# Two gated cross-attention blocks on Trainium2: logit and rank products move to the values' PSUM bank, and the loop body is shifted by one head

## The chip, the cores and the metric

The kernel runs on 1 core of one Trainium2 chip. What is measured is the device time of one execution of the whole program, in microseconds. An execution with the profiler on gave the trace; its own time is given beside its span below. TensorE is called PE here, VectorE DVE, ScalarE ACT, GpSimd POOL and the queue of SyncE SP.

## The reference

The program computes two layers over 16 sequences of 256 tokens with 512 features. Each layer is a gated cross-attention to a context of 256 tokens and a gated feed-forward. The change touches the first attention alone, and the part of it that prepares the routing of the experts:

```python
q = (text_hidden @ Wq).reshape(B, T_text, N_HEADS, HEAD_DIM)      # 16 heads of 128
k = (vision_tokens @ Wk)...; v = (vision_tokens @ Wv)...          # 8 heads, each for two of q
attn = softmax(q k^T / sqrt(HEAD_DIM)); out = (attn @ v) @ Wo
...
router_input = x * rsqrt(mean(x^2) + 1e-6) * root_size * router_scale
logits = router_input @ router_logits                              # 8 experts, the best 2 are used
```

The tokens are then sorted by expert. The place of a token in the list of its expert is the number of earlier tokens that chose the same expert: its rank.

## The kernel before, in words

`gated_cross_attention_and_route` works in two halves: eight of the sixteen heads for all 16 batches (batches 0 to 15 in the code), then the other eight for all of them (16 to 31). A half's projection is added to x by way of HBM. In the second half a batch that is finished is also normed, its router logits, its two best experts and the places of its tokens are computed, and its rows are written to the sorted list by indirect DMAs of POOL.

Products with 32-bit precision are made of three matmuls over a high and a low part: ACT copies the high part out of PSUM, DVE subtracts it to get the low part (`low`, L707), and PE multiplies high by high, high by low and low by high (`three`, L421 to L423).

All five engines run the same numbered steps (`all_steps`, L282), a step for each head and batch, 8 steps for a batch and 16 for a frame of two batches. What falls due in which step stands in `WHEN` (L232): an entry n with batch bb is due in step 8 bb + n. In step u the program order of PE (L529) is: the query product of head u+1, the scores of head u, the values of head u-4 (attention times v, into the bank `avb`), the projection of head u-5 (bank `ob`), then what is shared by a batch: `k0`, `k1`, `v0`, `v1` in steps 4 to 7 of each eight, the transposes of the normed x (`x0`, `x1` in steps 2 and 3 in the first half, `r0`, `r1` in steps 0 and 1 in the second), the logits `lg` (step 2, second half), the ranks `rk` (step 6, second half), and last the transposes of the probabilities of head u-2 into `ptb` (`turn_p`). DVE (L834) makes in this order `pt_lo`, the low part of the query, the row maxima, the reciprocals, `ot_lo` from `avb`, then the output `out` (step 4), the low parts of what is shared, and the chain of the routing: `rstat` 5, `rlink` 6, `rxn` 7, `scale_logits` 2, `top` 3, `hot_of` 4, `take_ranks` 6, `place` 7, `share_of` 1.

Query, k, v, x, `r`, `lg` and `rk` products take turns in two PSUM banks `pj0` and `pj1` (the ring). `number` (L260) gives each its turn in the order of issue; `wait_room` (L409) makes PE wait until the product two turns back has been taken out: by DVE's low part (`pj_lod`), for `r0` and `r1` by ACT's copy (`rt_done`), for `lg` and `rk` by DVE (`lg_taken`, `rk_taken`).

The steps are written out or looped by `all_steps`: steps -9 to 4 are straight code, then a hardware loop of seven passes over the 16 steps from 5 (`AHEAD`) to 20, two frames written out, a second loop of six passes, and the rest written out. Each engine has its own copy of the code, with its own branch at the end of a body (L286, L293). ACT also issues stores: the output in step 12, and in the steps of `FILL` and `FILL_LATER` a piece of the zeros with which `x_sorted` and `y_sorted` are filled, 42 pieces of 1792 KB each.

Of the kernel before, what the change touches and what calls it, by code (L numbers as in the profile page):

```python
# [11 lines left out]
P = 128  # L12
# [55 lines left out]
def gated_cross_attention_and_route(nc, x_in, x_half, x_out, xt_rows, ctx_rows, x_sorted, y_sorted, tile_table, weights, slots, listed, ctx_t, mask, gate, wq, wk, wv, wo,  # L68
# [13 lines left out]
    with ExitStack() as ctx:  # L82
# [89 lines left out]
        rt_done, lg_taken, rk_taken = sem("rt_done"), sem("lg_taken"), sem("rk_taken")  # L172
# [25 lines left out]
        FILL, FILL_LATER = (6, 8, 10, 14, 16, 18), (6, 8, 10, 12, 14, 16, 18)  # L198
        FILL_ROWS = SLOTS // (len(FILL) * (B // 2 - 1))
# [36 lines left out]
        ROUTED = ("r0", "r1", "lg", "rk")  # L236
        ONLY = {"load_x": (2, B), "load_ctx": (1, B), "ctx": (0, B), "keep_ctx": (0, B), "ctx_back": (B, TURNS), "load_res": (1, TURNS), "load_xt": (B, TURNS), "keep_xt": (0, B),
                "stats": (0, B), "xn": (0, B), "x0": (0, B), "x1": (0, B)}
        FIRST, AHEAD = -9, 5
# [42 lines left out]
        def all_steps(eng, step):  # L282
            half = B // 2
            for u in range(FIRST, AHEAD):
                step((0, 0, 0), u)
            with eng.Fori(0, half - 1) as i:  # L286
                for u in range(AHEAD, AHEAD + PAIR):
                    step((i, 0, half - 2), u)
            for u in range(AHEAD, AHEAD + PAIR):
                step((half - 1, half - 1, half - 1), u)  # L290
            for u in range(AHEAD, AHEAD + PAIR):
                step((half, half, half), u)
            with eng.Fori(half + 1, 2 * half - 1) as i:  # L293
# [26 lines left out]
        def item_psum(f, bb, use):  # L320
            b = room(f, bb, use)[:]
            if use in ("x0", "x1", "k0", "k1", "r0", "r1"):
                return b.rearrange("p (a s) -> p a s", a=2)
            if use in ("lg", "rk"):
                return b[:, 0:QT * E].rearrange("p (t e) -> p t e", e=E)
            return b if use in ("v0", "v1") else b[:, 0:S]

# [90 lines left out]
        def _(pe):  # L418
# [6 lines left out]
            def wait_room(f, bb, use):  # L425
                if not same(f, lambda k: number[2 * k + bb, use] >= 2):
                    return
                last_use = lambda k: uses[number[2 * k + bb, use] - 2]
                kind = same(f, lambda k: last_use(k)[1] if last_use(k)[1] in ROUTED else None)
                if kind is None:  # L430
                    pe.wait_ge(pj_lod, at(f, lambda k: split_number[last_use(k)] + 1))
                elif kind in ("r0", "r1"):
                    pe.wait_ge(rt_done, at(f, lambda k: 2 * (last_use(k)[0] - B) + int(kind[1]) + 1))
                else:
                    pe.wait_ge({"lg": lg_taken, "rk": rk_taken}[kind], at(f, lambda k: last_use(k)[0] - B + 1))
# [64 lines left out]
            def values(f, u):  # L500
# [5 lines left out]
                pe.wait_ge(ot_lod, count(f, u, 1))  # L506
# [29 lines left out]
            def logits_of(f, bb):  # L536
# [3 lines left out]
                wait_room(f, bb, "lg")  # L540
                out = item_psum(f, bb, "lg")
                for t in range(QT):
                    for c in range(FC):
                        mm = nc.tensor.matmul(out[:, t], xt1[:, c, t * P:(t + 1) * P], wr[:, c], start=(c == 0), stop=(c == FC - 1))
                mm.then_inc(pj_ready, 1)

            def ranks(f, bb):
                pe.wait_ge(run_link, at(f, lambda k: RUN_LINKS * (2 * k + bb - B) + 1))
                wait_room(f, bb, "rk")
                out = item_psum(f, bb, "rk")  # L550
                nc.tensor.matmul(out, before, picked, start=True, stop=False)
                nc.tensor.matmul(out, ones, run[:, 0:QT], start=False, stop=True).then_inc(pj_ready, 1)
# [3 lines left out]
            def step(f, u):  # L556
                if head(f, u + 1):
                    query(f, u + 1)
                if head(f, u):
                    scores(f, u)  # L560
                if head(f, u - 4):
# [23 lines left out]
        def _(act):  # L585
# [26 lines left out]
            def step(f, u):  # L612
# [32 lines left out]
                for to, first, steps in ((x_sorted, 0, FILL), (y_sorted, B // 2 + 1, FILL_LATER)):  # L645
# [17 lines left out]
        def _(pool):  # L663
# [5 lines left out]
            def step(f, u):  # L669
# [22 lines left out]
                for t in range(QT):  # L692
                    for bb in due(f, u, f"list{t}"):
                        if t == 0:
                            pool.wait_ge(filled, 16 * len(FILL) * (B // 2 - 1))
# [9 lines left out]
        def _(dve):  # L705
# [61 lines left out]
            def scale_logits(f, bb):  # L767
                dve.wait_ge(pj_ready, made(f, bb, "lg"))
                dve.nop(nofuse=True)
                r2 = roots1[:, bb % 2, 2:4].unsqueeze(2).to_broadcast([P, QT, E])  # L770
                V.tensor_tensor(logits, item_psum(f, bb, "lg"), r2, ALU.mult).then_inc(lg_taken, 1)
# [37 lines left out]
            def take_ranks(f, bb):  # L809
                dve.wait_ge(pj_ready, made(f, bb, "rk"))  # L810
                dve.nop(nofuse=True)
                V.tensor_tensor(rank, item_psum(f, bb, "rk"), list_start.unsqueeze(1).to_broadcast([P, QT, E]), ALU.add).then_inc(rk_taken, 1)
# [21 lines left out]
            def step(f, u):  # L834
# [75 lines left out]
                for bb in due(f, u, "lg"):  # L910
                    scale_logits(f, bb)
                for bb in due(f, u, "rk"):
                    take_ranks(f, bb)
                for bb in due(f, u, "top"):
                    top(f, bb)
                for bb in due(f, u, "hot"):
                    hot_of(f, bb)
                for bb in due(f, u, "share"):
                    share_of(f, bb)
                for bb in due(f, u, "place"):  # L920
                    place(f, bb)
# [1365 lines left out]
```

## Time and profile before

| | us |
|---|---|
| median of 3 runs | 3895.44 |
| lowest and highest | 3892.19, 3897.93 |
| the profiled execution | 3893.17 |
| its span | 3891.4 |
| PE busy in the span | 3609.7 (93%) |
| DVE busy | 2287.1 (59%) |
| ACT busy | 1838.1 (47%) |
| POOL busy | 1541.7 (40%) |

The first attention takes the first 1530 us or so, the experts follow, then the second attention and the feed-forward. Busy time counts instructions that work on data; waits, register operations and branches are not in it. A wait is put down to what released it, and "issue" is time in which an engine waited for nothing that the profile shows.

### The profile page before, as it was taken

The page shows a single profiled execution, that of the slowest core. Times are in us where ns is not written, and L with a number is a line of the kernel's source. Part 1 is how long each engine was busy: PE and PEld are TensorE (multiplying, and loading weights), DVE is VectorE, ACT ScalarE, POOL GpSimd, SP SyncE. Part 2 cuts the span into 40 slices and gives each one's busy share as a digit, 9 for nine tenths or more (in the row PEclk, how much of TensorE's full clock was granted, in tenths as well). Part 3 has the DMA queues.
Part 4 walks back from the last instruction along what each step waited for, and adds up shares of the span by engine and source line. Part 5 has one row for each costly group of instructions (what it writes and reads, how often), then busy time and mean ns, then how long its engine had stood idle before and what let it go on. Part 6 is the DMA issues. An engine that isn't in the chain of part 4 may idle for free. (4 is left out here: it accounts for less than half of the span.)

```text
span 3891.4 us, 70414 instructions
## 1 busy us (share of the span) xinstructions
PE 3609.7 (93%) x23276; PEld 3119.7 (80%) x23276; DVE 2287.1 (59%) x5703; ACT 1838.1 (47%) x4718; POOL 1541.7 (40%) x1517
## 2 busy tenths in 40 slices
PE   8999999999999995999999947998899779999999
PEld 7999999998888895999999935666666457777777
DVE  6666666566666664766767657888888342222221
ACT  5445545544444442555555515777777532222222
POOL 3333333534343343665656535666666320000000
PEclk9999999999999997999999978999999789999999
DMA  6555555325555543566666641111111030000000
GB/s 216 189 201 207 210 205 193 109 103 208 204 204 206 204 161 137 221 231 236 231 236 238 232 162 45 51 56 56 53 55 38 19 110 22 22 22 22 22 22 22
DMA packets 225060, 523.42 MB, mean 135 GB/s; under 512 B 12401, under 2 KB 25202, under 8 KB 220290
## 3 DMA queue, kind: packets, MB, share of 16 engines
q1 hardware_dynamic: 118402, 297.01, 21.5%
q10 hardware_dynamic: 96224, 190.92, 13.3%
q0 software_dynamic: 10272, 33.63, 2.6%
q8 instruction: 64, 1.05, 0.1%
q14 instruction: 98, 0.80, 0.1%
HBM read 270.39 MB, written 251.13 MB: 134 GB/s over the span
## 5 line engine op out<-in xcount | busy, mean ns | idle before, releaser
L674 POOL TENSOR_SCALAR a_prob<-a_prob,a_rinv 128x256 f32<-128x256 f32 x512 | 472.6, 934 | 866.6 <-DVE a_rinv L857 866.6
L621 ACT ACTIVATE a_prob<-a_prob,a_low_bias 128x256 f32<-128x256 f32 x512 | 256.5, 502 | 449.7 <-DVE a_low_bias L848 449.7
L1175 DVE TENSOR_TENSOR e_w_lo<-e_w_raw,e_w_hi 128x1024 fp32r<-128x1024 f32 (+1 forms) x316 | 381.7, 1249 | 42.6 <-ACT e_w_hi L1133 42.4
L2141 DVE TENSOR_TENSOR f_h_lo<-f_h_f,f_h_hi 128x512 fp32r<-128x512 f32 x128 | 92.1, 720 | 459.7 <-ACT f_h_hi L2117 459.7
L1081 PE MATMUL e_gb<-e_xt_hi,e_w_hi 128*128 128x256 f32 x1248 | 355.3, 285 | 5.8 <-DVE e_xt_lo L1175 5.8
L1082 PE MATMUL e_gb<-e_xt_lo,e_w_hi 128*128 128x256 f32 x1248 | 355.1, 284 | 0.0
L1083 PE MATMUL e_gb<-e_xt_hi,e_w_lo 128*128 128x256 f32 x1248 | 355.0, 284 | 0.0
L1065 POOL TENSOR_TENSOR e_act_hi<-e_act_f,e_zeros 128x256 fp32r<-128x256 f32 x156 | 233.8, 1499 | 281.7 <-DVE e_act_f L1195 281.7
L421 PE MATMUL a_pj<-a_xt,a_wq_hi 128*128 128x256 f32 x1024 | 312.5, 305 | 15.8 <-DVE a_v_lo L707 14.6
L2115 ACT ACTIVATE f_h_f<-f_hb,f_b_sb 128x512 f32<-128x512 f32 x128 | 88.2, 689 | 487.4 <-PE f_hb L2040 427.6
L423 PE MATMUL a_pj<-a_xt,a_wq_lo 128*128 128x256 f32 x1024 | 291.5, 285 | 0.0
L422 PE MATMUL a_pj<-a_xt,a_wq_hi 128*128 128x256 f32 x1024 | 291.2, 284 | 0.0
L707 DVE TENSOR_TENSOR a_ot_lo<-a_avb,a_ot_hi 128x256 fp32r<-128x256 f32 x256 | 108.7, 425 | 285.6 <-ACT a_ot_hi L626 285.6
L1728 POOL TENSOR_TENSOR d_prob<-d_prob,d_rinv 128x480 f32<-128x480 f32 x256 | 261.9, 1043 | 0.0
L1081 PEld LDWEIGHTS e_gb<-e_xt_hi,e_w_hi 128*128 128x128 f32 x1248 | 241.5, 193 | 7.8 <-issue 4.6
L1082 PEld LDWEIGHTS e_gb<-e_xt_lo,e_w_hi 128*128 128x128 f32 x1248 | 241.6, 194 | 1.4
L1083 PEld LDWEIGHTS e_gb<-e_xt_hi,e_w_lo 128*128 128x128 f32 x1248 | 241.4, 193 | 0.0
L1620 ACT ACTIVATE d_prob<-d_sc,d_nmax 128x240 f32<-128x240 f32 x512 | 233.9, 472 | 1.8 <-issue 1.8
L707 DVE TENSOR_TENSOR a_pt_lo<-a_ptb,a_pt_hi 128x512 fp32r<-128x512 f32 x256 | 175.5, 685 | 66.1 <-ACT a_pt_hi L615 43.5
L421 PEld LDWEIGHTS a_pj<-a_xt,a_wq_hi 128*128 128x128 f32 x1024 | 196.9, 192 | 19.7 <-issue 16.8
L1627 ACT COPY d_pt<-d_ptb 128x512 f32<-128x512 f32 x256 | 151.2, 591 | 124.7 <-PE d_ptb L1529 124.1
L2038 PE MATMUL f_ob<-f_w_hi,f_h_hi 128*128 128x512 f32 x512 | 203.6, 398 | 6.0 <-DVE f_h_lo L2141 6.0
(343 smaller groups left out, 11271.1 us busy)
## 6 DMA issues: line engine op xcount, KB each, us to landing
e_w_raw<-in_w_gate SPq DMA_DIRECT2D x41, 2048.0 KB, 7.9
x_sorted<-a_blank ACTq DMA_DIRECT2D x42, 1792.0 KB
y_sorted<-a_blank ACTq DMA_DIRECT2D x42, 1792.0 KB
e_w_raw<-in_w_out SPq DMA_DIRECT2D x41, 1024.0 KB, 5.3
e_xg<-x_sorted SPq DMA_DIRECT2D x41, 512.0 KB, 8.4
y_sorted<-e_y_sb SPq DMA_DIRECT2D x39, 512.0 KB, 2.8
xt_rows<-a_xt SPq DMA_DIRECT2D x16, 1024.0 KB, 4.8
a_xt<-xt_rows SPq DMA_DIRECT2D x16, 1024.0 KB, 5.0
```

Source lines behind the costliest of these rows:

```text
L421: nc.tensor.matmul(out, a_hi, b_hi, start=start, stop=False)
L422: nc.tensor.matmul(out, a_hi, b_lo, start=False, stop=False)
L423: return nc.tensor.matmul(out, a_lo, b_hi, start=False, stop=stop)
L621: e = nc.scalar.activation(prob[:, u % 4, t], prob[:, u % 4, t], ACT.Exp, bias=low_bias[:, u % 2, t:t + 1], scale=-1.0, accum_out=rsum[:, ...
L674: p = nc.gpsimd.tensor_scalar(prob[:, u % 4, t], prob[:, u % 4, t], rinv[:, u % 2, t:t + 1], None, ALU.mult)
L707: return nc.vector.tensor_tensor(out, raw_in, hi.bitcast(F32), ALU.subtract)
L1081: nc.tensor.matmul(out, a_hi, b_hi, start=start, stop=False)
L1082: nc.tensor.matmul(out, a_hi, b_lo, start=False, stop=False)
L1083: return nc.tensor.matmul(out, a_lo, b_hi, start=False, stop=stop)
L1175: return nc.vector.tensor_tensor(out, raw, hi.bitcast(F32), ALU.subtract)
L1620: e = nc.scalar.activation(p[:, j, t, DCA:], s[:, j, t * S + DCA:(t + 1) * S], ACT.Exp, bias=nmax[:, n % 2, 1, 2 * j + t:2 * j + t + 1], a ...
L1728: T(p[:, j, :, DCA:], p[:, j, :, DCA:], r[:, 1, 2 * j:2 * j + 2].unsqueeze(2).to_broadcast([P, 2, S - DCA]), ALU.mult).then_inc(p_done, 1)
```

## The change

The logits and the ranks no longer take turns in the ring. They are written to the columns of the bank `avb` behind the 256 that the values use (`lg_out`, `rk_out`), with semaphores of their own (`lg_ready`, `rk_ready`). Since a bank is not written by PE while another engine reads it, PE issues them ahead of the values of their step and behind the wait for `ot_lo`, and DVE reads them behind the wait for `ot_hi` and ahead of `ot_lo`. The ring has 14 products for a batch instead of 16. A loop body starts at step 4 instead of 5, the first frame is written out, so that the first loop has six passes, and the pieces of the fill are issued in other steps, seven in each of six frames. `place` is written ahead of `share_of`.

```diff
-        FILL, FILL_LATER = (6, 8, 10, 14, 16, 18), (6, 8, 10, 12, 14, 16, 18)
-        FILL_ROWS = SLOTS // (len(FILL) * (B // 2 - 1))
+        FILL, FILL_LATER = (5, 6, 7, 9, 11, 14, 15), (5, 6, 7, 9, 11, 14, 15)
+        FILL_ROWS = SLOTS // (len(FILL) * (B // 2 - 2))
...
-        ROUTED = ("r0", "r1", "lg", "rk")
+        ROUTED = ("r0", "r1")
...
-        FIRST, AHEAD = -9, 5
+        FIRST, AHEAD = -9, 4
...
-            for u in range(FIRST, AHEAD):
+            for u in range(FIRST, AHEAD + PAIR):
                 step((0, 0, 0), u)
-            with eng.Fori(0, half - 1) as i:
+            with eng.Fori(1, half - 1) as i:
                 for u in range(AHEAD, AHEAD + PAIR):
-                    step((i, 0, half - 2), u)
+                    step((i, 1, half - 2), u)
...
+        lg_out, rk_out = (avb[:, S + n * QT * E:S + (n + 1) * QT * E].rearrange("p (t e) -> p t e", e=E) for n in range(2))
...
                 pe.wait_ge(pt_lod, count(f, u, 2))
                 if h == 0:
                     pe.wait_ge(pj_lod, split_made(f, bb, "v1"))
-                pe.wait_ge(ot_lod, count(f, u, 1))
...
-                wait_room(f, bb, "lg")
-                out = item_psum(f, bb, "lg")
                 for t in range(QT):
                     for c in range(FC):
-                        mm = nc.tensor.matmul(out[:, t], xt1[:, c, t * P:(t + 1) * P], wr[:, c], start=(c == 0), stop=(c == FC - 1))
-                mm.then_inc(pj_ready, 1)
+                        mm = nc.tensor.matmul(lg_out[:, t], xt1[:, c, t * P:(t + 1) * P], wr[:, c], start=(c == 0), stop=(c == FC - 1))
+                mm.then_inc(lg_ready, 1)
...
-                wait_room(f, bb, "rk")
-                out = item_psum(f, bb, "rk")
-                nc.tensor.matmul(out, before, picked, start=True, stop=False)
-                nc.tensor.matmul(out, ones, run[:, 0:QT], start=False, stop=True).then_inc(pj_ready, 1)
+                nc.tensor.matmul(rk_out, before, picked, start=True, stop=False)
+                nc.tensor.matmul(rk_out, ones, run[:, 0:QT], start=False, stop=True).then_inc(rk_ready, 1)
...
                     scores(f, u)
+                if head(f, u - 4):
+                    pe.wait_ge(ot_lod, count(f, u, -3))
+                elif due(f, u, "lg") or due(f, u, "rk"):
+                    pe.wait_ge(ot_lod, TURNS * HEADS + 1)
+                for bb in due(f, u, "lg"):
+                    logits_of(f, bb)
+                for bb in due(f, u, "rk"):
+                    ranks(f, bb)
                 if head(f, u - 4):
                     values(f, u - 4)
...
-                for bb in due(f, u, "lg"):
-                    logits_of(f, bb)
-                for bb in due(f, u, "rk"):
-                    ranks(f, bb)
                 if head(f, u - 2):
                     turn_p(f, u - 2)
...
-                dve.wait_ge(pj_ready, made(f, bb, "lg"))
+                dve.wait_ge(lg_ready, turn(f, bb, 1 - B))
...
                 if head(f, u - 4):
                     dve.wait_ge(ot_hid, count(f, u, -3))
+                for bb in due(f, u, "lg"):
+                    scale_logits(f, bb)
+                for bb in due(f, u, "rk"):
+                    take_ranks(f, bb)
+                if head(f, u - 4):
                     low(ot_lo[:, (u - 4) % 2], avb[:, 0:S], ot_hi[:, (u - 4) % 2]).then_inc(ot_lod, 1)
```

## Rows read from the trace of the kernel before

**Rows 1.** Busy time by window: start:end, length, PE, PEld, DVE, ACT, POOL, PEclk, DMA, GB/s
```profile
226.27:314.11 87.84, 87.84 (x635) 82.24 (x634) 56.22 (x178) 43.55 (x127) 31.68 (x34) 1.00 0.56 203
1038.27:1137.23 98.96, 94.64 (x675) 88.36 (x674) 59.90 (x229) 42.28 (x126) 39.41 (x42) 0.98 0.56 204
```
**Rows 2.** Waits of PE from 850 to 1500 us: total, times, longest
```profile
PE a_pj L421 <- DVE a_v_lo L707: 14.6, 13, 1.9
PE a_ptb L497 <- DVE a_pt_lo L707: 9.3, 6, 1.7
```
**Rows 3.** Timeline of PE, a rank step: start, length, what, idle before
```profile
1082.25 0.36 PE L421 MATMUL a_pj<-a_xt,a_wq_hi 128*128 128x256 f32 x1
...
1088.37 0.36 PE L421 MATMUL a_pj<-a_xt,a_wq_hi 128*128 128x256 f32 x1
...
1094.06 0.29 PE L551 MATMUL a_pj<-a_xn 128*128 128x16 f32 x2
...
1094.43 0.64 PE L497 MATMUL a_ptb<-a_ident,a_prob 128*128 128x128 f32 x4
1095.71 0.38 PE L421 MATMUL a_pj<-a_xt,a_wq_hi 128*128 128x256 f32 x1 [0.64 <-DVE a_v_lo L707]
...
1101.77 0.36 PE L421 MATMUL a_pj<-a_xt,a_wq_hi 128*128 128x256 f32 x1
```
**Rows 4.** Timeline of PE about the first and a later jump
```profile
932.86 0.36 PE L421 MATMUL a_pj<-a_xt,a_wq_hi 128*128 128x256 f32 x1
...
955.84 0.36 PE L421 MATMUL a_pj<-a_xt,a_wq_hi 128*128 128x256 f32 x1
...
1129.23 0.36 PE L421 MATMUL a_pj<-a_xt,a_wq_hi 128*128 128x256 f32 x1
...
1136.85 0.63 PE L497 MATMUL a_ptb<-a_ident,a_prob 128*128 128x128 f32 x4 [1.70 <-DVE a_pt_lo L707]
...
1146.17 0.52 PE L421 MATMUL a_pj<-a_xt,a_wq_hi 128*128 128x256 f32 x1 [1.92 <-DVE a_v_lo L707]
...
1153.75 0.36 PE L421 MATMUL a_pj<-a_xt,a_wq_hi 128*128 128x256 f32 x1
```
**Rows 5.** Busy time by window, behind the jump at 1037
```profile
1048.00:1050.00 2.00, 2.00 (x11) 2.00 (x11) 1.01 (x4) 0.00 (x0) 0.00 (x0) 0.50 1.03 384
```
**Rows 6.** Timeline of DVE about the jump at 1132
```profile
1124.02 0.69 DVE L707 TENSOR_TENSOR a_pt_lo<-a_ptb,a_pt_hi 128x512 fp32r<-128x512 f32 x1
1125.23 0.42 DVE L707 TENSOR_TENSOR a_q_lo<-a_pj,a_q_hi 128x256 fp32r<-128x256 f32 x1 [0.52 <-ACT a_q_hi L610]
...
1131.62 0.17 DVE L794 TENSOR_TENSOR a_xn<-a_xn 128x8 f32<-128x8 f32 x1
1136.01 0.69 DVE L707 TENSOR_TENSOR a_pt_lo<-a_ptb,a_pt_hi 128x512 fp32r<-128x512 f32 x1 [4.22 <-issue]
```
**Rows 7.** Timeline of DVE behind a jump of the first half
```profile
226.89 0.69 DVE L707 TENSOR_TENSOR a_pt_lo<-a_ptb,a_pt_hi 128x512 fp32r<-128x512 f32 x1 [0.88 <-ACT a_pt_hi L615]
```
**Rows 8.** DMA queues, 1038.27:1137.23 and 1133:1136.2 (packets, MB, share); branches of L293
```profile
q14 instruction: 5, 0.04, 0.1%
...
q14 instruction: 1, 0.01, 0.6%
...
L293 DVEq COMPARE_BRANCH  x6: 56/63/68, 935.4 to 1428.6; - x6
```
**Rows 9.** Timeline of ACT and PE, a step with logits
```profile
1111.86 0.59 ACT L633 COPY a_w_raw<-a_pj 128x512 f32<-128x512 f32 x1
...
1114.25 0.28 PE L421 MATMUL a_avb<-a_pt_hi,a_v_hi 128*128 128x256 f32 x1
...
1116.35 1.85 PE L544 MATMUL a_pj<-a_xn,a_w_raw 128*128 128x8 f32 x16
```
**Rows 10.** Timeline of SP and DVE, first half: load and use of x
```profile
221.31 0.41 SPq L336 DMA_DIRECT2D a_x_sb<-in_x  x1
...
244.12 1.27 DVE L876 BATCH_NORM_STATS2 a_stats<-a_x_sb 128x6 f32<-128x512 f32 x2
```

More of the change, by code:

```diff
@@ L171, in gated_cross_attention_and_route @@
         rstat_link, rroot_done, xn1_done = sem("rstat_link"), sem("rroot_done"), sem("xn1_done")
-        rt_done, lg_taken, rk_taken = sem("rt_done"), sem("lg_taken"), sem("rk_taken")
+        rt_done, lg_taken, rk_taken, lg_ready, rk_ready = sem("rt_done"), sem("lg_taken"), sem("rk_taken"), sem("lg_ready"), sem("rk_ready")
         top_link, gap_done, odds_done, picked_done, share_link, place_link, pos_done, run_link = (
@@ L323, in item_psum @@
                 return b.rearrange("p (a s) -> p a s", a=2)
-            if use in ("lg", "rk"):
-                return b[:, 0:QT * E].rearrange("p (t e) -> p t e", e=E)
             return b if use in ("v0", "v1") else b[:, 0:S]
+        lg_out, rk_out = (avb[:, S + n * QT * E:S + (n + 1) * QT * E].rearrange("p (t e) -> p t e", e=E) for n in range(2))
         block = ctx.enter_context(nc.Block())
@@ L431, in wait_room @@
                     pe.wait_ge(pj_lod, at(f, lambda k: split_number[last_use(k)] + 1))
-                elif kind in ("r0", "r1"):
+                else:
                     pe.wait_ge(rt_done, at(f, lambda k: 2 * (last_use(k)[0] - B) + int(kind[1]) + 1))
-                else:
-                    pe.wait_ge({"lg": lg_taken, "rk": rk_taken}[kind], at(f, lambda k: last_use(k)[0] - B + 1))
             def shared(f, bb, use):
@@ L644, in step @@
                     split(n)
-                for to, first, steps in ((x_sorted, 0, FILL), (y_sorted, B // 2 + 1, FILL_LATER)):
+                for to, first, steps in ((x_sorted, 1, FILL), (y_sorted, B // 2 + 1, FILL_LATER)):
                     if f[1] == first and f[2] > first and u in steps:
@@ L694, in step @@
                         if t == 0:
-                            pool.wait_ge(filled, 16 * len(FILL) * (B // 2 - 1))
+                            pool.wait_ge(filled, 16 * len(FILL) * (B // 2 - 2))
                             pool.wait_ge(pos_done, turn(f, bb, 1 - B))
@@ L767, in scale_logits @@
             def scale_logits(f, bb):
-                dve.wait_ge(pj_ready, made(f, bb, "lg"))
+                dve.wait_ge(lg_ready, turn(f, bb, 1 - B))
                 dve.nop(nofuse=True)
                 r2 = roots1[:, bb % 2, 2:4].unsqueeze(2).to_broadcast([P, QT, E])
-                V.tensor_tensor(logits, item_psum(f, bb, "lg"), r2, ALU.mult).then_inc(lg_taken, 1)
+                V.tensor_tensor(logits, lg_out, r2, ALU.mult).then_inc(lg_taken, 1)
             def top(f, bb):
@@ L809, in take_ranks @@
             def take_ranks(f, bb):
-                dve.wait_ge(pj_ready, made(f, bb, "rk"))
+                dve.wait_ge(rk_ready, turn(f, bb, 1 - B))
                 dve.nop(nofuse=True)
-                V.tensor_tensor(rank, item_psum(f, bb, "rk"), list_start.unsqueeze(1).to_broadcast([P, QT, E]), ALU.add).then_inc(rk_taken, 1)
+                V.tensor_tensor(rank, rk_out, list_start.unsqueeze(1).to_broadcast([P, QT, E]), ALU.add).then_inc(rk_taken, 1)
                 V.tensor_tensor(run[:, 0], run[:, 1], picked[:, 1], ALU.add).then_inc(run_link, 1)
@@ L909, in step @@
                     rxn(f, bb)
[L910 to L913, printed above, removed]
                 for bb in due(f, u, "top"):
@@ L917, in step @@
                     hot_of(f, bb)
+                for bb in due(f, u, "place"):
+                    place(f, bb)
                 for bb in due(f, u, "share"):
                     share_of(f, bb)
-                for bb in due(f, u, "place"):
-                    place(f, bb)
             all_steps(dve, step)
```

## The prediction

> **What bounds the kernel now.** I read the profile from the whole to the stage, then to one frame, then to one wait. The page's row of slices says that TensorE (PE) is busy nearly everywhere, so time can only come from its idle stretches. The windows show where they are: a frame (two batches, 16 steps) of the first attention's first half has PE busy for all of its 87.84 us, a frame of the second half takes 98.96 us with 94.64 busy, and the granted clock is 0.98 there against 1.00 [rows 1]. All that the change touches in the first half is thus beside a PE that never waits; the second half has the room. The waits of PE there are of two families: 13 waits of a query product for `v_lo`, 14.6 us, and 6 of the transposes for `pt_lo`, 9.3 us [rows 2].
>
> In the timeline the first family sits behind the rank products. The step that ends with them runs from the query at 1088.37 to the next at 1095.71, 7.34 us, with PE idle for 0.64 before the second [rows 3]. The reason is in the ring of two banks: the values' half `v0` takes one bank, `rk` the other, and the next query wants `v0`'s bank although DVE has just begun to split it. Without the wait the step would be a value step (1095.71 to 1101.77, 6.06 us) plus the rank products (1094.06 to 1094.43, 0.37): 6.43. So each such place costs 7.34 - 6.43 = 0.91.
>
> The second family, and the large members of the first, sit at the seam where the second loop jumps back (it makes five jumps, in front of step 5 of a frame). Three steps there, 1129.23 to 1153.75, take 24.52 us [rows 4]; the same three away from a jump would take 6.11 (the k step, as 1082.25 to 1088.37) + 6.43 + 6.06 = 18.60. So a jump costs 5.92. The rows name the parts: 1.70 idle for `pt_lo`, 1.92 for `v_lo`, and behind that the granted clock at 0.50, the 1.2 GHz level, in a window of 2 us in which PE never pauses [rows 5]. In the first of the five passes the clock stayed up: 932.86 to 955.84 is 22.98, a cost of 4.38.
>
> Why is `pt_lo` late? DVE ends its step-4 work with L794 at 1131.79 and begins `pt_lo` at 1136.01; its idle 4.22 us is put down to nothing but "issue" [rows 6]. At the same jump in the first half, DVE waits 0.88 us, for ACT [rows 7]. The DMA view tells the two loops apart: in a second-half frame the instruction queue q14 moves 5 packets, 0.04 MB, so 8 KB each; one of them lies in the stall, and the jump is the branch at L293 [rows 8]. The first-half frame's list has only the two data queues (q10, q1) and no instruction queue. DVE fetches its code anew at each jump of the second loop and not of the first.
>
> **Part 1: logits and ranks leave the ring.** Removed: the ring slots `lg` and `rk`, and with `rk` the wait for `v_lo`, since the next query then takes the bank of the query before. Of the 13 places 8 are away from a jump (16 batches; 5 are at a jump, the last three have no query behind them): 8 x 0.91 = 7.3 us. What is late next? In that step `pt_lo` is done some 2.7 us before its transposes, and later DVE work waits for PE's products, so it moves forward with them. I take 0.
>
> Added: PE waits for `ot_lo` ahead of the logits and ranks instead of ahead of the values, the same count a little earlier in time. Moved: 1.85 us of logit products and 0.37 of ranks stand ahead of the values and the projection. They need ACT's second copy of x, 1111.86 to 1112.45, and PE arrives at 1114.25, 1.8 us later [rows 9]: no wait. Queued behind are the values, then ACT's `ot_hi`, DVE's scaling, one short operation, and `ot_lo`, which the projection of the next step wants some 3 us on. Cost 0, cover 1.8 us. Only in the drain, where PE waits for DVE and ACT anyway, do these logits precede the values of head 254: between 0 and 1.85; I take 0.5, as most of it only changes places with the logits behind the projection.
>
> **Part 2: the body starts at step 4.** If the stall stayed 4.22 us, it would come after step 3. DVE starts `pt_lo` of step 4 at 1124.02; its run to 1131.79 holds 0.5 to 0.6 us of slack (0.52 for ACT at 1125.23 [rows 6]). Moved 4.2 later and with the slack used up, `pt_lo` of step 5 would start at 1135.4 instead of 1136.01: PE would still wait about 1.05 instead of 1.70, and about 0.35 more in tenths ahead of the transposes of step 4, the values and the ranks; the 1.92 goes with the ring and, with no long idle, so does the low clock. A jump would cost 1.4 instead of 5.9.
>
> **Part 3: first frame unrolled.** This moves code, and I think it decides more than the step does. I numbered DVE's records in order from its first (waits, register operations and branches too), each loop body once. The first body is 261 instructions at positions 86 to 346, the second 406 at 744 to 1149 (the branches of the second: six, first and last in [rows 8]). The 8 KB packets come when DVE passes the middle of a block of 128: at positions 63, 203, 330, 451, 574, 703, 840, 968, 1091 (64 past a multiple of 128, give or take 11), each bringing the next block. The second body lies in blocks 5 to 8 and passes 1088, the middle of block 8, so block 9 is fetched; at the jump block 5 is gone. The first lies in blocks 0 to 2, passes 320 and has block 3 fetched: four blocks, and block 0 is still there. So four blocks stay, five do not, as I read it.
>
> Now the change. It adds steps 5 to 19 of frame 0 as straight code: 186 instructions (the steps of a body without register operations). It swaps step 116 (14) for step 148 (26) ahead of the second loop. The second body starts at 744 + 186 + 14 - 26 = 918, 22 past the block border at 896, and ends at 1323, 427 past it: under 448, the middle of its fourth block. No fifth block, no fetch, no stall. The margin is 21 instructions above and 22 below; I may be off by some 8 in register operations. The first body starts near 272 and needs three blocks. Then a jump costs what it costs in the first half: nothing. Gain 4.38 + 4 x 5.92 = 28.1.
>
> The Trainium skill (Runtime: NRT & Kernel Launch, Instruction fetch mechanics) says that the buffer is refilled in 16 KiB blocks of 256 instructions, that only two of them are held, and that a taken branch to a block outside these waits for a DMA. By that rule of the Trainium skill the second body spans three blocks before (512 to 1279) and after (768 to 1535), and the stall would stay, which is what the first rival below gives. The first loop, in two such blocks, agrees with that rule too; the 8 KB packets in the trace do not.
>
> The fills: 42 as before, now seven in each of six frames instead of six in each of seven, at steps 5, 6, 7, 9, 11, 14, 15. The load they could delay is `x_sb`: issued at 221.31, used by DVE at 244.12 [rows 10]; the fills come behind it. DMA share is 0.56 in a frame. Cost 0; cover some 17 us. The order of `place` and `share` changes nothing, as they never fall in one step.
>
> **The sum.** 7.3 + 28.1 - 0.5 = 34.9 us. The profiled execution took 3893.17 (span 3891.4), so it would be 3858.3; the median of the three runs is 2.3 above it: 3895.44 - 34.9 = 3860.5 us.
>
> **Rivals.**
> *The stall stays* (chance 0.25). The code that stays is less than four blocks, and the second body, as long as before, is fetched anew at each jump wherever it begins. For it: my limit rests on one loop that fits and one that doesn't. Against it: the positions of the packets. The gain is 7.3 + 28.1 - 5 x 1.4 - 0.5 = 27.9: 3867.5.
> *The waits only change their names* (0.07): DVE, not the ring, bounds the steps around the ranks, so PE waits for `pt_lo` or `q_lo` instead. Against it: DVE is busy 59.9 of 98.96 us [rows 1]. It would leave the jump's step-4 relief at most, about 5 us: 3890.
> *Slower* (0.04): the logits wait at PE, with the values, the projection and the transposes queued behind. It decides once ACT's copy lands over 1.8 us later than now; every microsecond beyond costs 16 of them (16 batches), so from 2.2 beyond the whole gain is gone, and at 3 beyond the time is 3860.5 + 48 = 3908.5. ACT's 42.28 busy us in a frame speak against it.
>
> **How the numbers follow.** The forecast, stall gone, has 0.64: 3860.5, its own range 3856 to 3865 (the clock elsewhere may shift by a window or two, the runs differ by 5.7 us). With the first rival the range is 3856 to 3872; what lies outside is the last two rivals and a miscount's tail. A measurement can tell about 0.2% (7.8 us) from no change. Faster by more: 0.64 + 0.25 + a little of the second rival, 0.90; within it 0.06; slower 0.04.
>
> **What would show it.** Right: no idle of a query for `v_lo`; q14 without packets within the second loop; no "issue" stall on DVE; second-half frames of 92.1 us (98.96 - 5.92 - 0.91) at clock 1.00; first-half frames at 87.84. Stall stays: five q14 packets a frame, 4.2 us of DVE issue ahead of step 4 and frames of 93.5. Wrong altogether: PE waits ahead of L544 or of the values, or idle time in the first half.

## The result and the profile after

The changed kernel takes 3876.55 us in the median of 6 runs (3873.48 to 3879.29); the kernel before took 3892.94 beside it (6 runs, 3891.99 to 3897.93). The ratio is 0.9959, 95% interval 0.9947 to 0.9970. It is faster, by 16.4 us (0.4%) where 34.9 were forecast, and 3876.55 lies above the upper end of the range (3872). The profiled execution took 3879.29 us (span 3877.4), 13.9 less than the profiled one of before.

In the first attention most of it came as forecast. The windows of the changed kernel, the same two frames as [rows 1]:

```profile
226.27:314.11 87.84, 87.84 (x635) 82.24 (x634) 56.32 (x179) 43.80 (x126) 31.62 (x34) 1.00 0.62 224
1031.07:1123.82 92.75, 92.75 (x675) 86.78 (x673) 59.05 (x229) 42.29 (x127) 39.29 (x42) 1.00 0.61 218
```

A frame of the second half went from 98.96 to 92.75 us, PE counts as busy for all of it and the clock is full. The view of PE's waits from 850 to 1440 us, which had the two families of [rows 2], is empty. A rank step is 6.50 us long instead of 7.34 (PE, as in [rows 3]):

```profile
1077.58 0.36 PE L421 MATMUL a_pj<-a_xt,a_wq_hi 128*128 128x256 f32 x1
...
1084.08 0.36 PE L421 MATMUL a_pj<-a_xt,a_wq_hi 128*128 128x256 f32 x1
```

DVE about the jump, which is now one step earlier (answers to [rows 6]), and the instruction queue in the second window (answers to [rows 8]):

```profile
1112.25 0.16 DVE L778 TENSOR_TENSOR a_xn<-a_xn 128x2 f32<-128x2 f32 x1
1115.25 0.69 DVE L704 TENSOR_TENSOR a_pt_lo<-a_ptb,a_pt_hi 128x512 fp32r<-128x512 f32 x1 [2.83 <-issue]
```
```profile
q14 instruction: 5, 0.04, 0.1%
```

So the stall did not go: DVE still fetches 5 packets a frame and idles 2.83 us at the jump. PE is hardly late for it: two steps behind the jump are 0.4 us longer together than elsewhere. The last query of the stage starts at 1445.45 us instead of 1476.25, 30.8 earlier. The second attention, whose code the change does not touch, works through 16 blocks of rows. It begins the first 29.5 us earlier (DVE's first L1821 at 2283.41; its counterpart, L1823 of the kernel before, at 2312.95), but the last only 14.0 us earlier (2979.50 and 2993.46). The span shows 14.0 as well: so nearly all that is missing, 15.6 us, is lost between the first and the last block of that stage. The windows from 2400 to 2950 us, before and then after:

```profile
2400.00:2950.00 550.00, 496.94 (x3439) 354.20 (x3440) 451.83 (x1056) 405.62 (x1301) 350.52 (x417) 0.98 0.17 53
```
```profile
2400.00:2950.00 550.00, 494.23 (x3327) 350.76 (x3327) 454.83 (x1022) 392.80 (x1259) 340.40 (x407) 0.95 0.17 52
```

In the same 550 us PE gets 3327 matmul records done instead of 3439, at a granted clock of 0.95 instead of 0.98. PE's waits in these windows, before and after:

```profile
PE d_pj L1499 <- DVE d_nrm L1856: 20.7, 12, 4.6
PE d_ptb L1529 <- ACT d_pt L1627: 16.1, 17, 2.2
```
```profile
PE d_pj L1497 <- DVE d_nrm L1854: 32.0, 12, 3.9
...
PE d_ptb L1527 <- ACT d_pt L1625: 5.7, 11, 0.5
```

One wait shrank by 10 us and another grew by 11. Both have one place in the pass of two blocks of rows (the loop at L1376). In the kernel before, ACT idles there at its jump:

```profile
2497.73 1.06 ACT L1640 ACTIVATE d_sq<-d_nrm 128x1024 f32<-128x1024 f32 x1 [2.72 <-issue]
```

In the changed kernel that idle time is gone, and so are ACT's packets: from 2450 to 2900 us q14 moves 26 packets before and none after. In its place a tiny operation of DVE takes 4.31 us, once a pass. DVE and then POOL, changed kernel:

```profile
2454.79 0.18 DVE L1892 RECIPROCAL d_rinv<-d_rsum 128x8 f32<-128x8 f32 x1
2454.97 0.25 DVE L1821 BATCH_NORM_AGGREGATE d_mv<-d_stats 128x2 f32<-128x6 f32 x2
2455.26 4.31 DVE L1385 TENSOR_SCALAR d_root<-d_mv 128x2 f32<-128x2 f32 x1
2459.48 0.21 DVE L1901 TENSOR_REDUCE d_nmax<-d_sc 128x4 f32<-128x64 f32 x1
```
```profile
2454.11 1.01 POOL L1693 DMA_INDIRECT d_y_sb<-y_sorted,d_slot_here  x1 [0.83 <-POOL d_slot_here L1683]
2455.14 0.31 POOL L1724 TENSOR_TENSOR d_prob<-d_prob,d_rinv 128x64 f32<-128x64 f32 x1
2455.39 1.93 POOL L1726 TENSOR_TENSOR d_prob<-d_prob,d_rinv 128x480 f32<-128x480 f32 x2
2457.28 1.04 POOL L1731 TENSOR_TENSOR d_nrm<-d_nrm,d_hrstd 128x512 f32<-128x512 f32 x1
2458.28 1.25 POOL L1737 TENSOR_TENSOR d_x_sb<-d_x,d_bo_sb 128x512 f32<-128x512 f32 x1
```

The same place before, DVE and then POOL:

```profile
2488.38 0.18 DVE L1894 RECIPROCAL d_rinv<-d_rsum 128x8 f32<-128x8 f32 x1
...
2488.84 0.17 DVE L1387 TENSOR_SCALAR d_root<-d_mv 128x2 f32<-128x2 f32 x1
```
```profile
2488.64 0.29 POOL L1726 TENSOR_TENSOR d_prob<-d_prob,d_rinv 128x64 f32<-128x64 f32 x1
```

DVE's operation starts 0.47 us behind its reciprocal in both (0.46 before). POOL starts 0.35 behind it after and 0.26 before. With these 0.09 us, DVE is held until POOL's five instructions in a row are through; without them it takes 0.17 us. The rows of POOL say where they come from: its gather L1693 ends at 2455.12, after the reciprocal has begun, and L1724 follows at once. The same split holds wherever this operation follows a reciprocal, in eleven of the traces (changed kernel, before, e1, e2, e4, e5, e6, e8, e9, e10, e12): in 109 places POOL starts 0.26 to 0.27 us behind the reciprocal and DVE takes 0.17, in 31 it starts 0.35 to 0.43 behind and DVE takes 4.31 to 4.40. POOL is thus ahead of DVE in both; it isn't simply the first to start that wins, and why 0.09 us decide is not shown. The Trainium skill (SBUF — State Buffer, Who interferes with whom) says that DVE and GpSimd share one pair of ports by an exclusive lock, and that `tensor_scalar` can be among the operations that take it. The hold agrees with that; here it outlasted a whole run of POOL's instructions, 4.31 us, and not only one.

### The profile page after: what moved, and what is told of

It reads as the page before. It is cut to its first block and busy times, and to the rows that moved or that the text cites. A ratio compares the mean times of both kernels' runs of the same rounds, so it can differ in the third digit from the quotient of the medians.

```text
span 3877.4 us, 70183 instructions
## 1 busy us (share of the span) xinstructions
PE 3617.4 (93%) x23276; PEld 3121.9 (81%) x23276; DVE 2296.4 (59%) x5703; ACT 1838.5 (47%) x4718; POOL 1536.2 (40%) x1517
## 5 line engine op out<-in xcount | busy, mean ns | idle before, releaser
L2036 PE MATMUL f_hb<-f_xt_hi,f_w_hi 128*128 128x512 f32 x512 | 205.4, 401 | 1.5 <-DVE f_xt_lo L2139 1.5
```

The source lines that it names most:

```text
L2036: nc.tensor.matmul(out, a_hi, b_hi, start=start, stop=False)
```

## The experiments

Unless it is said otherwise, the time expected and measured is the median, and the ratio is against the kernel before, run beside it.

**1. Only the ring (e4_ring).** The products in the values' bank, with the loops as before.

```diff
-        FIRST, AHEAD = -9, 4
+        FIRST, AHEAD = -9, 5
-            for u in range(FIRST, AHEAD + PAIR):
+            for u in range(FIRST, AHEAD):
-            with eng.Fori(1, half - 1) as i:
+            with eng.Fori(0, half - 1) as i:
```
(against the changed kernel; the fills as before)

> Only the first part of the change: logit and rank products in the values' bank, with the loops starting at step 5 from frame 0 and the old steps of the fills. Prediction's part 1: PE's waits for v_lo and the 0.91 us waits go in 8 places, 7.3 us; DVE's stall of 4.2 us at each jump and its 5.9 us stay; ACT's loop in the second attention stays where it was (four blocks), so nothing is lost there: 3893 - 7.3 = 3885.6 us. Rival (what the jump costs depends on the ring): up to 28 us more are gained here, 3860 us.

3876.59 us, ratio 0.9958 (0.9945 to 0.9971): 16 us, not 7.3. The last query starts at 1458.02, 18.2 us earlier than before. Away from the jump a rank step is 6.50 us instead of 7.34, as forecast. But the jump is cheaper too. The five heads about it take 32.01 us instead of 34.76; PE waits for `pt_lo` as before and no longer for `v_lo` behind it:

```profile
1129.76 0.63 PE L495 MATMUL a_ptb<-a_ident,a_prob 128*128 128x128 f32 x4 [1.68 <-DVE a_pt_lo L704]
...
1148.41 0.63 PE L495 MATMUL a_ptb<-a_ident,a_prob 128*128 128x128 f32 x4 [0.48 <-DVE a_pt_lo L704]
```

**2. Only the shift (e5_shift).** Loops from step 4, first frame in straight code, new fill steps; the ring as before.

```diff
-        FIRST, AHEAD = -9, 5
+        FIRST, AHEAD = -9, 4
-            with eng.Fori(0, half - 1) as i:
+            with eng.Fori(1, half - 1) as i:
```
(against the kernel before)

> Only the second part of the change: loops start at step 4, first frame in straight code, new steps of the fills; logit and rank products stay in the shared ring. The 0.91 us at the rank steps stay. If DVE's stall at the jump is hidden from step 4 on with the ring as it was, the five jumps give back some 4 to 5.5 us each, 20 to 26 us in the first attention; if the wait for v_lo in the rank step just behind the jump still meets it, less, down to 2.7 us a jump (what the two parts differ by: in the changed kernel a jump costs 2.7 us less than with the ring alone), 12 us. ACT's loop in the second attention lies as in the changed kernel (three blocks of 128, no fetches) and by theory A costs 14 us there: 3893 - (12 to 26) + 14 = 3881 to 3895 us. By rival B (the loss hangs on when the stage is entered) the sum is open by as much: 3867 to 3895 us.

3862.28 us, ratio 0.9917 (0.9903 to 0.9932): 14 us better than the whole change, outside of what either theory gave. In the first attention it gains 15.4 us (last query at 1460.86): 3.9 at each of three jumps (30.86 us for the five heads), 2.1 at the first and 2.4 at the last, less 0.8 for a later start of the first queries. One wait is left at a jump:

```profile
1138.54 0.38 PE L421 MATMUL a_pj<-a_xt,a_wq_hi 128*128 128x256 f32 x1 [1.74 <-DVE a_v_lo L707]
```

In the second attention its blocks of rows take 44.4 us each, L1385's counterpart is never held within the loop, and ACT fetches nothing, although ACT's loop lies within one place of where the changed kernel has it. So ACT's place cannot be what brings the hold by itself.

**3. The place of ACT's loop (e1, e2, e6, e8).** First with empty instructions on ACT:

```diff
             act.wait_ge(c_loaded, 16 * len(consts))
+            for _ in range(100):
+                act.nop(nofuse=True)
```
(e2: 20 of them, in the kernel before)

> The changed kernel with 100 empty instructions on ACT while it waits for the second attention's first weights, so that the body of ACT's loop there (307 instructions) starts 100 places later in its program and nothing else is touched. Theory A (the lost 14 us hang on where ACT's loop lies: with the body over four blocks of 128 ACT fetches at each jump, the phase of the pipeline is the old one and DVE's L1385 slips in ahead of POOL): fetches by ACT come back at each pass (5 packets a pass), the pass takes about 92.1 us instead of 95.8 us, the median goes from 3876.5 us to about 3862 us. Rival B (the loss comes from the way the stage is entered, earlier by 28.5 us and with another state of the clock): ACT's fetches come back too, the pass stays at 95.8 us, the median at 3876 us or some us above.

> The kernel before with 20 empty instructions at the same place, so that the body of ACT's loop touches three blocks of 128 instead of four. Theory A: ACT's fetches in this loop go (0 packets a pass), DVE's L1387 is held for 4.3 us once a pass by POOL's run, the pass grows from 92.1 to about 95.8 us, the median from 3893 us to about 3907 us. Rival B: fetches go and the pass stays at 92.1 us or falls by what ACT's 2.7 us stall cost, at most 2 us a pass: 3881 to 3893 us. Rival C (no blocks of 128 with four held): ACT's fetches stay as they are and so does the time.

3879.44 us, 0.9966 (0.9953 to 0.9979), and 3891.55 us, 0.9998 (0.9988 to 1.0007). The empty instructions never reached the program, so these are second measurements of the changed kernel and of the one before. They show that the hold of 4.3 us comes in every pass of one and in none of the other. Then with waits that are met long ago, which do take up places (two to an instruction):

```diff
+            for _ in range(200):
+                act.wait_ge(c_loaded, 16 * len(consts))
```
(e6, in the changed kernel; e8: 40 of them, in the kernel before)

> The changed kernel with 100 further semaphore instructions on ACT (waits that are met long ago) ahead of the second attention's work, so that its loop body lies at 1318 to 1624 of its program instead of 1218 to 1524 and touches four blocks of 128. This is what e1 was to test, whose empty instructions did not get into the program. Theory A: ACT fetches 5 packets a pass, the hold of DVE by POOL goes or comes less often, a pass of two blocks takes about 92.5 us instead of 95 us, the median is near 3862 us. Rival B: fetches come back, passes stay at 95 us or get longer by ACT's stall of 2.7 us, the median is 3876 to 3890 us.

> The kernel before with 20 further semaphore instructions on ACT ahead of the second attention's work: its loop body moves from 1080 to 1386 to 1100 to 1406 and touches three blocks of 128 instead of four (what e2 was to test). Theory A: ACT's fetches in the loop go, the hold of DVE's L1387 by POOL (4.3 us) comes once a pass, the pass of two blocks grows from 92.7 to about 95 us, the median from 3893 to about 3907 us. Rival B: fetches go, the hold doesn't come and the pass loses ACT's stall: 3880 to 3893 us. Rival C: ACT's fetches stay, the time too.

e6: 3891.23 us, 0.9993 (0.9983 to 1.0003). e8: 3878.75 us, 0.9959 (0.9945 to 0.9972). Both go against theory A. With ACT's body over four blocks of 128 the changed kernel is 13 us slower (0.0034 of 3894) and the hold stays; with the body over three the kernel before gains 16 us and no hold appears within its loop. From 2450 to 2900 us the instruction queue moves, first in e6 and then in e8:

```profile
q14 instruction: 26, 0.21, 0.2%
```
```profile
q14 instruction: 3, 0.02, 0.0%
```

The added waits also delay the start of the stage. What they do to the stage itself is told by the time from its first block of rows to its last (the first and last start of `d_mv` on DVE, L1821 in the changed kernel):

| kernel | ACT fetches in its loop | DVE held once a pass | first block of rows | last block of rows | between |
|---|---|---|---|---|---|
| e8 | no | no | 2317.78 | 2982.31 | 664.5 |
| e5 | no | no | 2297.27 | 2956.22 | 659.0 |
| before | yes | no | 2312.95 | 2993.46 | 680.5 |
| changed | no | yes | 2283.41 | 2979.50 | 696.1 |
| e6 | yes | yes | 2290.65 | 2986.66 | 696.0 |

What is shown: where nothing is held, ACT's fetch costs the second attention 16 us (before against e8), and the change took it away by moving the loop from 1080 to 1218. Beside the hold it costs nothing there: e6 takes as long as the changed kernel. Of what e6 loses, 7.2 us are the later start, behind 100 added instructions. The loss that hides the gain is larger than it looked, and it has another cause.

**4. The place of DVE's loop (e9, e10).** The shift alone and the whole change differ, in the second attention, by 4 places of DVE (2007 and 2003). Side by side, instruction by instruction, the two loops differ in a few waits and their order (about numbers 102 to 109 and 231), and then in number 237, at 2003 + 237 = 2240, 64 past a multiple of 128: a border at which packets come. It starts 0.14 us behind the one before it, which is longer too (0.22 us, 0.17 in e9). Changed kernel:

```profile
2539.26 0.20 DVE L1892 RECIPROCAL d_rinv<-d_rsum 128x8 f32<-128x8 f32 x1
2539.39 0.22 DVE L1901 TENSOR_REDUCE d_nmax<-d_sc 128x4 f32<-128x64 f32 x1
2539.53 1.15 DVE L1902 TENSOR_REDUCE d_nmax<-d_sc 128x4 f32<-128x960 f32 x1
...
2540.73 1.54 DVE L1805 SCALAR_TENSOR_TENSOR d_x<-d_y_sb,d_w_here,d_x 128x512 f32<-128x512 f32 x1
```

The test adds 4 places to the changed kernel, and 71 to the kernel before (which bring its number 237 onto such a border):

```diff
+            for _ in range(8):
+                dve.wait_ge(zeroed, 2)
             dve.wait_ge(zeroed, 2)
```
(e10: 142 of them)

> The changed kernel with 4 further semaphore instructions on DVE (waits met long ago) ahead of the second attention's work, so that DVE's loop body starts at 2007 of its program instead of 2003. Theory E (a block border of 128 lies at 64 modulo 128; in the changed kernel it falls on instruction 237 of the body, L1902, which starts 0.14 us behind L1901 there instead of 0.09 us; these 0.05 us let POOL take the port ahead of DVE's L1805, 1.54 instead of 0.74 us, and through it of L1385, 4.31 us, once a pass): both holds go, blocks take 44.4 and 44.4 us instead of 45.2 and 49.3 to 50.1 us, as with the shift alone, whose second attention was 37 us shorter; the median goes from 3876.5 to about 3840 us. Rival F (the rhythm is set by how the stage is entered): 45.2 and 49 to 50 us stay, 3876 us.

> The kernel before with 71 further semaphore instructions on DVE ahead of the second attention's work: the loop body starts at 1875 instead of 1804, so that the border falls on its instruction 237 as in the changed kernel. ACT's body stays in four blocks and goes on fetching. Theory E: the 0.14 us between L1903 and L1904, the hold of L1807 (1.5 us) and of L1387 (4.3 us, once a pass) appear; with ACT's fetches on top, as in e6 (45.2 and 48 to 50 us a block against 44.4 and 46.7 to 48.4), 2 to 3 us a pass and the same again where the last blocks lose it: 3905 to 3915 us. Rival F: 3893 us, at most some 4 us more for the added instructions.

e9: 3844.43 us, 0.9874 (0.9858 to 0.9890), 32 us faster than the changed kernel. e10: 3908.71 us, 1.0036 (1.0024 to 1.0048), slower than the kernel before. Both as theory E had them. The changed kernel and e9 enter the stage at the same time (2283.41 and 2283.74), so the start of the stage is not what differs; it takes 696.1 and 658.9 us from the first block of rows to the last, 37 us less (more than the 32 of the medians: the profiled execution of the changed kernel was its slowest, and e9 loses 1.6 us behind the last block). In e10, where ACT fetches too, the hold costs less: 699.8 us instead of 680.5, and 14.5 us in the medians. The same place in e9, DVE and then POOL, which is now the one that waits (2.46 us instead of 1.93):

```profile
2537.97 0.20 DVE L1894 RECIPROCAL d_rinv<-d_rsum 128x8 f32<-128x8 f32 x1
2538.09 0.17 DVE L1903 TENSOR_REDUCE d_nmax<-d_sc 128x4 f32<-128x64 f32 x1
2538.18 1.15 DVE L1904 TENSOR_REDUCE d_nmax<-d_sc 128x4 f32<-128x960 f32 x1
...
2539.38 0.74 DVE L1807 SCALAR_TENSOR_TENSOR d_x<-d_y_sb,d_w_here,d_x 128x512 f32<-128x512 f32 x1
```
```profile
2538.51 2.46 POOL L1726 TENSOR_TENSOR d_prob<-d_prob,d_rinv 128x480 f32<-128x480 f32 x2
```

What the tests show is that the place of DVE's code decides. That a border makes the instruction on it start late is not shown: in the kernel before the border 1984 falls on number 180, an operation of the same kind (L1904), which starts 0.09 us behind the one before it there as in all the others.

And e10, where both holds have come to the kernel before:

```profile
2579.23 1.52 DVE L1809 SCALAR_TENSOR_TENSOR d_x<-d_y_sb,d_w_here,d_x 128x512 f32<-128x512 f32 x1
...
2588.16 4.32 DVE L1387 TENSOR_SCALAR d_root<-d_mv 128x2 f32<-128x2 f32 x1
```

In e9's window PE is at full clock again:

```profile
2400.00:2950.00 550.00, 506.78 (x3574) 363.32 (x3575) 470.04 (x1096) 420.53 (x1349) 366.45 (x434) 1.00 0.17 54
```

**5. The held operation moved (e3, e7, e11).** The statistics' end and the first root step go ahead of the reciprocal that releases POOL.

```diff
                 links(i, u, 1)
+                for bb, in due(i, u, "stats"):
+                    aggregate(i, bb)
+                    links(i, u, 2)
                 if pair(i, u - 1):
...
                     V.reciprocal(rinv[:, n % 4], rsum[:, n % 4]).then_inc(r_done, 1)
-                for bb, in due(i, u, "stats"):
-                    aggregate(i, bb)
-                links(i, u, 2)
+                if not due(i, u, "stats"):
+                    links(i, u, 2)
```
(e3 and, with the 4 places of e9, e11: in the changed kernel; e7: in the kernel before)

> The changed kernel with the variance and the first step of the root (L1821, L1385) put ahead of the reciprocal that releases POOL, in the one step of each block that has them. Theory A (DVE's L1385 is held while POOL runs L1724, L1726, L1731 and L1737 back to back, and that is what delays L1901 to L1904, L1854 and so PE): L1385 takes 0.17 us, the 4.31 us row is gone, PE's wait for d_nrm falls from 3.88 to under 2 us, the half-clock stretches behind it go, the pass falls to about 92 us and the median to about 3862 us; a later operation of the root may be held instead, for at most 3 us, off the path. Rival D (the hold is a symptom; the clock or the scores are late for another reason): the pass stays near 95.8 us, the median at 3876 us.

> The kernel before with the same move of L1821 and L1385 ahead of the reciprocal as e3. In e3 a pass of two blocks fell from 95 to 87.4 us. If the hold of DVE's small operation is what separates the two kernels there, the passes of before (92.7 us) have little to gain: 3885 to 3893 us. If the order also shortens what before loses, the passes come to the 87.4 us of e3 plus what ACT's fetch stall costs (0 to 2.7 us each): 3860 to 3878 us.

> e9 and e3 together: DVE's body 4 places later and the first root step ahead of the reciprocal. e3 had blocks of 44.6 and 42.8 us; in its 44.6 us block the step with the border was 5.33 us long instead of 4.40 us (L1805 held). Theory E: that hold goes, both blocks take 42.8 to 43.7 us, 6 passes of 0.9 to 1.8 us less: 3822 to 3828 us. Rival F: as e3, 3833 us.

e3: 3832.98 us, 0.9841 (0.9828 to 0.9854), the lowest median of all, 43.6 us below the changed kernel's. e7: 3877.64 us, 0.9955 (0.9942 to 0.9969). e11: 3835.73 us, 0.9849 (0.9835 to 0.9862), not to be told from e3. In e3:

```profile
2457.49 0.17 DVE L1385 TENSOR_SCALAR d_root<-d_mv 128x2 f32<-128x2 f32 x1
2457.66 0.20 DVE L1895 RECIPROCAL d_rinv<-d_rsum 128x8 f32<-128x8 f32 x1
...
2459.26 0.89 DVE L1389 TENSOR_TENSOR d_root<-d_rstd 128x2 f32<-128x2 f32 x1
```

e3 beats what theory A gave by 29 us, since the move also helps where nothing is held: blocks take 44.6 and 42.8 us in turn, against 44.4 and 44.4 in e9. e7 shows the same in the kernel before (17.5 us), beside ACT's fetches. e3 keeps the hold of L1805 and e11 has lost it, with no gain: the hold that costs is that of L1385.

**6. A second loop in three blocks (e12_short_body).** To see whether the stall at the jump of the first attention is the fetch, in the kernel before. It leaves out the shares of the chosen experts and takes a constant for them, so that DVE also has less to do in each pass and the output is not that of the reference.

```diff
-                for bb in due(f, u, "share"):
-                    share_of(f, bb)
...
+            for _ in range(176):
+                dve.wait_ge(id_done, 16)
+            nc.vector.memset(weights[:], 0.25)
             all_steps(dve, step)
```

> The kernel before with a DVE loop body in the second half of the first attention that lies in three blocks of 128. For that the calculation of the shares (the weights of the chosen experts, L797 to L807, some 40 instructions a pass) is left out and the weights are a constant, so that the output isn't the reference's; 88 semaphore instructions ahead of DVE's steps put the body at 833 to 1192, and 15 in the second attention put its loop back where it was. Steps, ring, and the loop's start at step 5 are those of the kernel before. Theory E (blocks of 128 with borders at 64 modulo 128, three of them held through a loop; the stall at the jump is their fetch and nothing else): no packets of DVE's queue at the jumps, no idle time of 4.2 us put down to issue, and the jump steps fall from 8.00, 8.94, 7.58 to 6.11, 7.34, 6.07 us: 3.5 us at the first jump and 5.0 us at each of four, 23.5 us; some us may be lost at the start to the added instructions; the median goes from 3894 to 3871 us, up to 3876 us. Rival (the jump itself costs the time, or the blocks are larger): the stall stays, 3890 to 3897 us.

3878.97 us, 0.9957 (0.9943 to 0.9970). The steps about the jump, from 1128.70 on, are 6.11, 7.34 and 6.07 us, to the hundredth what was expected, and from 940 to 1230 us q14 has no packet. DVE and PE at the jump:

```profile
1131.60 0.69 DVE L707 TENSOR_TENSOR a_pt_lo<-a_ptb,a_pt_hi 128x512 fp32r<-128x512 f32 x1 [0.34 <-issue]
```
```profile
1142.15 0.38 PE L421 MATMUL a_pj<-a_xt,a_wq_hi 128*128 128x256 f32 x1 [0.64 <-DVE a_v_lo L707]
```

The idle time is 0.34 us instead of 4.22. The last query starts 15.5 us earlier than before although the 88 instructions cost 8.0 us at the start (the query of head 4 at 57.09 instead of 49.14): 23.5 us, as worked out. The steps away from the jumps are as long as before, so that DVE's smaller load is not what gains them.

## Why the prediction was right or wrong

**The bound.** Right: PE's idle time in the second half was the room, and now it is all used.

**Part 1, the ring.** The rank step came out at 6.50 us (6.43 forecast), 0.84 instead of 0.91 in 7 places and 0.76 in the eighth: 6.6 us for 7.3. Missed: the logit steps are 0.06 longer (6.49 against 6.43), 0.8 us in 14. The products ahead of the values make nobody wait, as said.

**Part 2, the body from step 4.** Too careful: a stall of 2.83 us that begins there costs 0.4 us (two steps behind the jump take 5.25 and 5.37 us instead of 5.12 and 5.13), where 1.4 us a jump had been worked out. The whole change takes 29.28 us for the five heads about a jump instead of 34.76. Each part alone gives some of it (ring 2.75, shift 3.9), both together 5.5: they hide partly the same wait, which the prediction had booked to the jump alone.

**Part 3, no fetch.** Wrong, and it mattered little for the first attention (25.6 us at the jumps, 28.1 forecast). The body starts at 920 and ends at 1322 (918 and 1323 forecast), but the rule on the blocks was misread. The packets come at the borders themselves, which lie at 64 past a multiple of 128, not in the middle of blocks; a body in three such blocks runs from what is held (e12, e8, and the loops of 261 to 307 instructions that fit), one in four fetches at each jump (DVE's second loop before and after, ACT's in the second attention before, e6). With 403 instructions, more than 384, this body can't fit anywhere. The trace of before held the test that I did not make: ACT's loop of the second attention, at 1080 to 1386, fetched 5 packets a pass, while my blocks (8 to 10, with 11 fetched: four) would have held it.

So the first rival's mechanism happened, the stall stays. The gain in this stage, 30.8 us, lies between the rival's 27.9 and the forecast's 34.9, nearer to the rival's. The rule of the Trainium skill quoted in part 3 (Runtime: NRT & Kernel Launch, Instruction fetch mechanics) gives a fetch too for this loop. It does not fit the others: 1080 to 1386 and, in e8, 1100 to 1406 span the same two blocks of 256, and one fetches 26 packets in 450 us and the other 3. With borders 64 later these two would fit it, but then the changed kernel's loop, 920 to 1322, would lie in two blocks (832 to 1343), and it is fetched.

The first attention's sum: 6.6 (ranks) - 0.8 (logits) + 21.7 (four jumps) + 3.9 (the first) - 0.8 (a later start of the first queries, 49.97 instead of 49.14) = 30.6, against 30.8 in the trace and 34.9 forecast.

**The step that failed** is in part 3, where moved code was priced for DVE's loops of the first attention only, and everything behind it at nothing. The change shifts ACT's program by 138 places and DVE's by 199, so the loop of the second attention lands elsewhere on both:

- ACT's body comes to lie in three blocks instead of four: alone, a gain of 16 us (e8).
- DVE's body gets a block border right on L1902, which starts 0.05 us later there; L1385 then waits 4.31 us once a pass: a loss of 32 us where ACT does not fetch (changed kernel against e9), 14.5 where it does (e10).

The two are not to be added up freely, as each hides the other in part: from its first block of rows to its last the stage took 680.5 us and takes 696.1, 15.6 more. With 1.3 us lost ahead of it (0.5 were forecast for the drain), -30.8 + 1.3 + 15.6 = -13.9 us; the spans differ by 14.0, the medians by 16.4.

**The rivals.** "The stall stays" was right in what happens; its 3867.5 is 9 us below the measured time, since it too left out what the later stage does. The logits never waited, and the waits did not change names within the stage. None had a change of time outside the first attention, so the range was too narrow on the upper side. My own first theory after the result, that the missing fetch of ACT brings the hold, was wrong: e8 loses the fetch and gets no hold, e6 gets the fetch and keeps the hold.

**Open.** The chain from the late L1902 over L1805 to POOL's 0.09 us is read from rows; the tests show that its two ends come and go together, not each link. What about the place of DVE's body starts the chain is open too: it comes with a body at 2003 and 1875 (both 83 past a multiple of 128) and not at 1800, 1803, 1804 and 2007. Outside of the loop the kernel before has the hold too, with 4.40 us at 2395.0. Why the first queries start 0.8 us later was not tried; it comes with the shift (e5: 49.91), not with the ring (e4: 49.06).

## What to carry to other kernels

Code that grows or shrinks moves every loop behind it: for each loop of each engine, count which blocks its body touches before and after, and look for the engine's packets in its passes, in all stages and not only in the one that is edited. Where a short DVE operation reads SBUF just behind the one that releases a long run of POOL, its cost hangs on a tenth of a microsecond; put it ahead of the release (43.6 us here). With that order the 4 places of DVE that otherwise cost 32 us changed nothing (e3, e11); where ACT's code lies still counts (e7 takes 659.6 us there, e3 652.2). Before a small result is credited to an edit, compare the untouched stages of both traces.

## What the runs showed of the hardware

- A loop body in three blocks of 128 instructions (borders at 64 past a multiple of 128, counted from the first record) makes no fetch; in four, 5 packets of 8 KB a pass and an idle time at the jump of 4.22 us on DVE (2.83 in the changed kernel) and 2.72 on ACT, of which 0 to 5 us a pass reach PE.
- Where nothing is fetched, the place of a loop body still shifts single instructions by 0.05 us (L1902 and its counterpart in e10: 0.14 against 0.09 us behind the one before it); other instructions on a border show no such shift.
- DVE held by POOL waits for as long as POOL's instructions follow each other: 4.31 us for an operation of 0.17. It comes when POOL starts 0.12 us or less ahead of DVE's operation and not at 0.20. Elsewhere POOL is the one that waits, 2.46 us instead of 1.93.
- The changed kernel, e1 and e6 begin the stage's first block of rows at 2283.4 to 2290.7 us (first L1821) and all have the hold in every pass of the loop, as has e10, entering at 2314.2; before (2313.0), e2, e4, e5, e8 and e9 (2283.7) have it in none. What decides is fixed in the program, not in the run.
